# Nine leading identity matmuls, and the first head's scores and maximum moved ahead in the start-up of a decoder layer

**Profile.** One profiled execution on the slowest core, in us unless ns is written; L12 is line 12 of the kernel. 1 busy time (PEld: TensorE's weight loads), 2 busy tenths in 40 slices (PEclk: granted clock), 3 DMA queues, 4 the chain that ended last, 5 costly groups with the idle time before them and its releaser, 6 DMA issues.

```text
span 210.2 us, 3398 instructions
## 1 busy us (share of the span) xinstructions
PE 158.7 (75%) x1097; PEld 135.4 (64%) x1097; DVE 156.9 (75%) x380; ACT 122.4 (58%) x312; POOL 65.5 (31%) x75
## 2 busy tenths in 40 slices
PE   0539759998879888876999890848699999506992
PEld 0438557876758666555886580818699999506991
DVE  1588869999899999799989670769537997009981
ACT  3466757997677777774757182468512496700640
POOL 2200745364452823226010040017303240414342
PEclk9999969999999999999999999599859999965998
DMA  6928751552445442220200000000000000000000
GB/s 153 197 50 243 206 151 34 124 149 74 132 100 150 103 101 50 55 50 2 50 3 0 0 2 0 3 2 2 0 0 3 0 3 2 0 0 0 28 0 25
DMA packets 20112, 11.79 MB, mean 56 GB/s; under 512 B 7752, under 2 KB 19072, under 8 KB 20096
## 3 DMA queue, kind: packets, MB, share of 16 engines
q1 hardware_dynamic: 19824, 11.45, 22.3%
q10 hardware_dynamic: 272, 0.13, 0.2%
HBM read 7.11 MB, written 0.26 MB: 35 GB/s over the span
## 4 chain that ended last, share of the span: by engine, by line
DVE 40%; issue 22%; PE 18%; POOL 8%; ACT 6%; DMA 2%; POOLq 1%; DVEq 0%; ACTq 0%
DVE probs L972 9%; DVE qk L958 8%; DVE nmax L964 8%; PE bank L583 3%; PE bank L584 3%; PE bank L585 3%; POOL probs L361 3%; POOL v L330 2%; DVE wlo L1121 2%; ACT qk L428 2%; POOL rstd L322 2%; POOL mask L339 2%; PE bank L655 1%; DMA xr<-x 1%; DVE oT L980 1%
## 5 line engine op out<-in xcount | busy, mean ns | idle before, releaser
L486 ACT ACTIVATE wqkv<-bank,b1s 128x256 f32<-128x256 f32 x64 | 25.8, 489 | 25.6 <-PE bank L585 25.5
L436 ACT ACTIVATE probs<-bank,nmax 128x256 f32<-128x256 f32 x64 | 29.8, 474 | 17.7 <-DVE nmax L964 17.5
L972 DVE TENSOR_SCALAR probs<-probs,rden 128x256 f32<-128x256 f32 x64 | 26.2, 451 | 1.1
L583 PE MATMUL bank<-whi,w2hi 128*128 128x256 f32 x64 | 19.9, 312 | 9.3 <-DVE wlo L1121 9.3
L964 DVE TENSOR_REDUCE nmax<-bank 128x2 f32<-128x512 f32 x32 | 22.0, 688 | 5.1 <-PE bank L629 4.6
L1121 DVE TENSOR_TENSOR wlo<-wqkv,whi 128x512 fp32r<-128x512 f32 x32 | 24.0, 767 | 0.2
L958 DVE TENSOR_TENSOR qk<-bank,qk 64x512 fp32r<-64x512 f32 x32 | 22.0, 689 | 1.9 <-ACT qk L428 1.1
L428 ACT ACTIVATE qk<-bank 64x512 fp32r<-64x512 f32 x32 | 18.9, 590 | 6.3 <-PE bank L585 6.1
L361 POOL TENSOR_TENSOR probs<-probs,oT 128x256 f32<-128x256 f32 x16 | 14.4, 898 | 24.1 <-DVE oT L1136 15.2
L641 PE MATMUL bank<-ident,probs 128*128 128x128 f32 x128 | 20.6, 285 | 1.2 <-DVE probs L972 0.9
L444 ACT ACTIVATE probsT<-bank 128x512 f32<-128x512 f32 x32 | 19.2, 601 | 2.3 <-PE bank L641 2.0
(11 more groups left out here) (126 smaller groups left out, 415.3 us busy)
## 6 DMA issues: line engine op xcount, KB each, us to landing
kB<-qk SPq DMA_DIRECT2D x32, 128.0 KB, 2.4
wraw<-L_ffn_W SPq DMA_DIRECT2D x16, 256.0 KB, 3.1
wqkv<-L_attn_w_qkv SPq DMA_DIRECT2D x4, 256.0 KB, 4.7
wqkv<-L_attn_w_qkv SPq DMA_DIRECT2D x4, 128.0 KB, 3.5
wo<-L_attn_w_o SPq DMA_DIRECT2D x1, 512.0 KB, 5.4
ctx_sb<-ctx SPq DMA_DIRECT2D x1, 512.0 KB, 4.2
out<-xr SPq DMA_DIRECT2D x2, 128.0 KB, 1.9
xr<-x ACTq DMA_DIRECT2D x1, 128.0 KB, 3.2
```

Source lines behind the costliest of these rows:

```text
L436: last = nc.scalar.activation(probs[:, u % NP, t], bank_scores[u % 2][:, t * S:(t + 1) * S], ACT.Exp, bias=nmax[:, u, t:t + 1], accum_out= ...
L486: last = nc.scalar.activation(hidden_full(n)[:, i], ring(n)[:, i * S:(i + 1) * S], ACT.Gelu, bias=b1s[:, 2 * c + i:2 * c + i + 1])
L583: nc.tensor.matmul(dst, lhs[0], rhs[0], start=first, stop=False)
L972: last = nc.vector.tensor_scalar(probs[:, u % NP, t], probs[:, u % NP, t], rden[:, u, t:t + 1], None, ALU.mult)
```

**Starting point.**

- time, median of 3 runs: 207.98 us (207.96 to 208.18)
- span of the profiled execution: 210.2 us
- busy share of the span: PE 75%, PEld 64%, DVE 75%, ACT 58%, POOL 31%
- chain that ended last: DVE 40%, issue 22%, PE 18%, POOL 8%, ACT 6%, DMA 2%
- DVE busy, by stretch of the trace: 4.21 of 5 us from 15 to 20, 4.23 from 20 to 25, 4.07 from 25 to 30, 3.85 from 30 to 35, 9.69 of 10 from 40 to 50
- `kB` transfer: 2.4 us from issue to landing (median of 32)
- one exponential of 128x256 (L436): 474 ns mean, two to a unit

**Reference program.**

```
x = x + attn(layernorm(x), w_qkv, w_o)
    proj   = einsum('bpv,havn->bhapn', inputs, w_qkv)      # q, k, v: 16 heads of 64
    scores = einsum('bhqn,bhkn->bhqk', q, k) / sqrt(64)
    out    = einsum('bhqk,bhkn->bhqn', softmax(scores), v)
    return concat(out) @ w_o
x = x + xattn(layernorm(x), ctx)
x = x + ffn(layernorm(x))                                   # 8 experts, the best 2 weighted
```

**Patch.** Before any other work TensorE multiplies the identity by itself nine times, into a PSUM bank that nothing reads before it is overwritten. The scores of unit 0 go ahead of the projection of step 2. ScalarE does the exponentials of unit 0, then `high(2)`, ahead of weight pieces 5 and 6. VectorE takes the maximum of unit 0 before weight piece 4, and `low(2)` before pieces 5 and 6. The order after that is the old one.

```diff
             high(1)
             weights_hi(4)
+            exponentials(0)
+            high(2)
             weights_hi(5)
             weights_hi(6)
-            high(2)
-            exponentials(0)
...
             pe.wait_ge(identity_ready, 1)
+            for _ in range(9):
+                nc.tensor.matmul(bank_o[:, 0:P], ident[:, :], ident[:, :], start=True, stop=True)
             turn_tiles(0, xn)
             project(0)
             turn_tiles(1, xn)
             project(1)
+            scores(0)
             project(2)
 
             for i in range(41):
-                if i < UNITS:
+                if 0 < i < UNITS:
                     scores(i)
...
             nc.vector.tensor_copy(ones_r[:, :], ones[:, :])
+            row_max(0)
             weights_lo(4)
+            low(2)
             weights_lo(5)
             weights_lo(6)
 
             for i in range(47):
-                if i < UNITS:
+                if 0 < i < UNITS:
                     row_max(i)
...
-                if i % 2 == 0 and 2 <= i // 2 + 2 < STEPS:
+                if i % 2 == 0 and 3 <= i // 2 + 2 < STEPS:
                     low(i // 2 + 2)
```

**Forecast.** VectorE's list was taken to set the pace from about 15 us. A delay of 0.3 to 0.7 us, less something for a faster projection of step 3, gave plus 0.45 us: 208.4 us, range 207.0 to 209.4.

**Effect.** The kernel now needs 1.3% more time.

The changed kernel took 212.58 us (median of 4 executions: 209.17, 211.07, 214.09 and 214.93) against 207.97 us (207.84 to 208.18); the ratio is 1.0129, with a 95% interval of 1.0067 to 1.0191. It is slower, by 2.7 us, with an interval of 1.4 to 4.0. This and every later ratio leaves out disturbed executions (here the two longest); the medians do not.

The account below looks back on a forecast made before the run.

Parts of the forecast that it names:

- likeliest case: Whole kernel: slower, given a chance of 0.42 against 0.33 for faster and 0.25 for same; plus 0.45 us forecast.
- half of that is returned before the third [maximum]: VectorE's start-up: half of the second maximum's 1.2 us delay is regained before the third, which used to wait 0.64 us.
- The lag itself: VectorE's start-up: the second maximum was to come about 1.2 us later than in the old order.
- The 0.6 us from the warm-up: First projection at the faster matmul rate: 0.6 us gained at low(0) and low(1), kB landing at about 14.5 us.
- The way to the other side: Slow stretch before the wait at 31.04 us runs faster: about 1 us back, ending at 207.2 us; faster had 0.33.

**Why the prediction was wrong.**

**The main cause.** The prediction had the mechanism and the direction of its likeliest case, and took its size for a sixth of what it was: plus 0.45 us forecast, 2.7 us measured (1.29% of 207.97, with an interval of 1.4 to 4.0 us). VectorE sets the pace from 15 us on. In the old order it split three weight pieces while the scores of the first head and the projection of the third step (a step is a pair of heads) were being made, and waited 0.72 us. In the new order it waits 1.34 us for the scores and 1.56 us for ScalarE's split of that projection, and does two of the pieces afterwards. The second softmax maximum starts at 21.98 us instead of 19.78. The size was then measured with identity matmuls that nothing reads put into TensorE's waits from 25 us on, in both orders, so that from about 20 us both ran at 2.4 GHz: the old order took 204.12 us and the reorder 206.90 us (medians), 2.8 us more, and the last of the 32 maxima lagged by 2.22 us. Up to that maximum VectorE was busy for 95.74 us in the old order and 95.45 us in the new one, so that the lag is waiting and nothing else: its waits for ScalarE's split grew from 1.1 to 2.7 us, those for scores from 1.8 to 2.8 us before 45 us. All of the added waiting lies before 45 us; after that the waits are equal. The added start-up waits are thus shown to cause most of the loss; the remaining 0.6 us lie behind 112 us and are not explained.

**The step that failed: "half of that is returned before the third [maximum]".** The prediction let the wait of 0.64 us before the third maximum absorb half of a lag of 1.2 us. That wait did go, but nothing was returned: the third maximum started 2.5 us late (24.48 against 21.95), because work that had run alone now met GpSimd. The first normalisation of the softmax took 0.62 us for its two instructions at 20.70 us in the old order; at 22.78, after GpSimd had begun to split expert weights at 21.73, it took 1.77. The Trainium skill's page "GPSIMD Engine Reference", section 1 (Specifications), says that GpSimd shares its SBUF interfaces with VectorE and that VectorE instructions in a two-port performance mode or with two SBUF inputs contend there. The traces agree that VectorE slows down beside GpSimd, with 0.62 us against 1.77 for the same two instructions; in the first 46 us of the two traces with TensorE's waits filled, each such pair that began while GpSimd was at work took 1.28 to 1.82 us and every other one 0.62 us. Over the whole of attention this slowing did not add to the loss, since other instructions met GpSimd in the old order instead (95.74 us busy against 95.45); with the waits filled, the lag fell to 0.81 us at the sixth maximum and was back at 1.91 us at the seventh. What was never returned is the added waiting: the later waits (1.4, 0.6, 0.4 and 0.3 us after 45 us) have the same length in both orders, so they moved along with the lag and were no slack to absorb it.

**The lag itself was mis-sized: 1.2 us forecast, 2.2 measured.** The prediction let VectorE be free at 14.5 us and the scores be there at 15.2 to 15.6 us, both on the gain of 0.6 us that it hoped for from the nine leading matmuls, with `kB`, the part of k that the scores need, landing that much earlier. VectorE was free at 15.04 us, as before (15.03). The transfer left 0.08 us earlier, the scores began at 15.15, their four matmuls took the slower 0.41 us, and the maximum could start at 16.38. Everything behind it, the exponentials, ScalarE's split and VectorE's, came later than forecast by about as much. The measured lag is the sum of the two waits less the old one (1.34 plus 1.56 less 0.72 is 2.18 us), without the credit.

**The 0.6 us from the warm-up did not come dependably.** In the trace of the change the first projection ran at 0.41 us a matmul, as before. With the nine matmuls alone one trace shows it at 0.28 us, and the second projection at 0.41 again; there `kB` left at 12.12 us instead of 12.75, so the size of the estimate was right where the faster rate came. The time ratio with the nine matmuls alone was 0.9973 (0.9942 to 1.0003). The Trainium skill's page "TensorE: Matmul & The Clock Gate", Part 1, says that the monitor behind this clock runs free of the kernel's start, so the same list meets it at another moment each time. The two traces agree with that.

**The way to the other side was real, and too small.** The prediction named TensorE at the faster rate before the wait at 31 us, worth about 1 us (its 208.4 less 1 would be 207.4, not the 207.2 that it gives). It came about: in the trace of the change the projection behind the last early weight piece ran at 0.28 us a matmul where the old trace had 0.41, and VectorE's wait fell from 1.86 to 0.81 us. That is why the fifth maximum starts at 30.93 us in the one trace and 31.04 in the other, and why these two traces look level there. It belongs to the execution and not to the order: with the waits filled, the old order has the short wait too (0.81 us).

**What carried the loss is the reorder.** Without the nine matmuls the kernel took 1.0146 (1.0102 to 1.019) of the old time. Of its halves, the scores ahead of the third projection, with the lists of VectorE and ScalarE unchanged, cost 1.8 us by the medians with TensorE's waits filled; in that trace the projection, and with it the split, comes later, and VectorE waits 1.30 us for it. The lists of VectorE and ScalarE make up the rest, 1.0 us by the same medians. By the lag at the last maximum the two shares are 0.65 and 1.6 us, so their division is open.

**What to carry to other kernels.**

In an in-order list, work that fills a wait is worth the length of the wait: before moving a first result ahead of it, add up both new waits and the moved work, and do not count on later waits to return the lag: here they moved along with it. To tell waiting from slower work, compare the busy time of the engine up to the same landmark in both traces; if it is equal, the lag is waiting. Where executions of one kernel differ by several us through TensorE's clock, compare two orders by landmarks in the trace (the n-th maximum), or fill TensorE's waits in both, before reading a small difference. Moving an early phase to the right can push it into another engine's phase, and the same instructions then take longer; a single landmark can show that delay (3.06 us at the third maximum) or its return (0.81 us at the sixth), so read several.

**What the runs showed of the hardware.**

TensorE's granted clock had two levels here, 1.0 and 0.5 of full speed (2.4 and 1.2 GHz), and fell after waits of the engine; where it fell differed between executions of one program. The stretch 144 to 146 us of the changed kernel, which follows a wait of 3.7 us and less than 1 us of matmuls, and 98 to 108 us of an execution of the old order, which follows waits of 1.5 and 1.9 us in the 8 us before (columns as above):

```profile
144.00:146.00 2.00, 2.00 (x12) 2.00 (x11) 1.90 (x7) 1.20 (x3) 2.00 (x2) 0.53 0.01 4
```
```profile
98.00:108.00 10.00, 9.95 (x46) 8.37 (x45) 6.43 (x17) 4.68 (x13) 0.51 (x1) 0.50 0.13 28
```

In the second one TensorE was at 1.2 GHz for 10 us while it was busy throughout.

The column of the granted clock misses the first slow stretch. From 8 to 9 us of the changed kernel it reads 1.00 while the matmuls of the projection take 0.41 us each; from 11 to 12 us of the trace with the nine matmuls alone it reads 0.50 at the same 0.41 us:

```profile
8.00:9.00 1.00, 1.00 (x6) 0.91 (x5) 0.35 (x3) 0.00 (x0) 0.52 (x1) 1.00 1.32 227
```
```profile
11.00:12.00 1.00, 0.59 (x3) 0.29 (x2) 0.97 (x3) 0.49 (x2) 0.00 (x0) 0.50 0.00 0
```

In the start-up the duration of a matmul is therefore the better sign of the rate.

Filling TensorE's waits from 25 us on (the longest was 9.3 us in the trace of the kernel before) with matmuls that nothing reads took the old order from 206.4 to 215.8 us in 13 executions to 203.5 to 206.1 us in 6, and to 0.9829 (0.9765 to 0.9892) of its time: more than any part of the change under study cost.
